# Adjacency strips loaded and processed in pairs, four of sixteen steps of a batch transposed on VectorE, and another order of groups in the mean layer

**Profiler page.** The page is one execution under the profiler, slowest core; times in us unless marked ns, Lnnn a source line. Parts: engine busy times, 40 slices in busy tenths (PEclk is TensorE's granted clock), DMA queues, the critical chain, the costliest instruction groups (busy, mean ns, idle before and its releaser), DMA issues.

```text
span 1904.8 us, 26992 instructions
## 1 busy us (share of the span) xinstructions
PE 1826.8 (96%) x10056; PEld 754.4 (40%) x10056; DVE 1082.1 (57%) x1979; ACT 837.3 (44%) x1142; POOL 475.5 (25%) x1416
## 2 busy tenths in 40 slices
PE   5768999999999999999999999999999999999898
PEld 3333444334443444434443334433444334433332
DVE  7777455765466554665547654477546765463303
ACT  8863465225642355524554245532555235540000
POOL 3651233112330133311332124310243113330000
PEclk8999999999999999999999999999999999999999
DMA  9973698978989699996899978998798978968000
GB/s 309 340 241 119 214 304 270 402 260 259 314 280 416 214 288 296 305 397 216 283 291 340 349 237 285 298 364 312 234 294 277 409 236 278 296 209 339 1 1 11
DMA packets 385460, 513.81 MB, mean 270 GB/s; under 512 B 47282, under 2 KB 309554, under 8 KB 370994
## 3 DMA queue, kind: packets, MB, share of 16 engines
q1 hardware_dynamic: 352930, 394.50, 64.1%
q10 hardware_dynamic: 32400, 117.59, 15.3%
HBM read 390.40 MB, written 121.63 MB: 269 GB/s over the span
## 4 chain that ended last, share of the span: by engine, by line
PE 86%; DVE 7%; issue 2%; ACT 2%; POOL 2%; DMA 0%; DVEq 0%; POOLq 0%
PE pacc L784 57%; PE unit L702 11%; PE kacc L728 10%; PE unit L715 3%; PE pacc L761 2%; PE pacc L754 2%; PE pacc L737 1%; DVE stat L646 1%; DVE xb L628 1%; DVE tmp L627 1%; DVE xb L629 1%; DVE tmp L625 1%; DVE nat L601 0%; ACT uT L444 0%; DVE tmp L544 0%
## 5 line engine op out<-in xcount | busy, mean ns | idle before, releaser
L784 PE MATMUL pacc<-aT,stat 128*64 128x512 f32 x5120 | 1167.0, 598 | 6.3 <-issue 5.0
L784 PEld LDWEIGHTS pacc<-aT,stat 128*64 128x64 f32 x5120 | 345.5, 137 | 664.2 <-issue 660.2
L601 DVE TENSOR_TENSOR nat<-nat,col 128x1024 f32<-128x1024 f32 x224 | 264.6, 1221 | 209.6 <-ACT col L476 208.6
L608 DVE SCALAR_TENSOR_TENSOR nat<-nat,unit 128x1024 f32<-128x1024 f32 x228 | 269.3, 1218 | 174.9 <-ACT unit L486 174.7
L486 ACT ACTIVATE unit<-unit 128x1024 f32<-128x1024 f32 x246 | 238.2, 1008 | 292.3 <-PE unit L715 292.3
L476 ACT ACTIVATE col<-unit 128x1024 f32<-128x1024 f32 x224 | 217.4, 1021 | 268.7 <-PE unit L702 268.2
L411 POOL TENSOR_TENSOR tiny<-kdeg 128x1 f32<-128x1 f32 x128 | 36.5, 285 | 1009.9 <-DVE nat L608 973.7
L702 PE MATMUL unit<-ident,col 128*128 128x128 f32 x1968 | 248.2, 279 | 16.1 <-DVE aT L608 6.8
L702 PEld LDWEIGHTS unit<-ident,col 128*128 128x128 f32 x1968 | 217.1, 142 | 102.9 <-DVE nat L608 50.2
L461 ACT ACTIVATE nat<-nat 128x1024 f32<-128x1024 f32 x230 | 240.8, 1055 | 0.2 <-DMA nat<-in_adj 0.2
L728 PE MATMUL kacc<-nat,xs 128*64 128x512 f32 x920 | 219.2, 597 | 5.2 <-POOL xs L427 5.2
(11 more groups left out here) (99 smaller groups left out, 1150.4 us busy)
## 6 DMA issues: line engine op xcount, KB each, us to landing
col<-in_adj SPq DMA_DIRECT2D x256, 512.0 KB, 8.7
nat<-in_adj SPq DMA_DIRECT2D x230, 512.0 KB, 5.6
turned_adj<-col ACTq DMA_DIRECT2D x224, 512.0 KB, 7.8
aT<-turned_adj SPq DMA_DIRECT2D x56, 2048.0 KB, 15.2
aT<-in_adj SPq DMA_DIRECT2D x26, 512.0 KB, 8.5
xb<-in_x SPq DMA_DIRECT2D x8, 512.0 KB, 10.1
out<-xb SPq DMA_DIRECT2D x16, 256.0 KB, 10.3
aT<-in_L_gnn_U ACTq DMA_DIRECT2D x1, 128.0 KB, 3.1
```

The source lines that it names most:

```text
L601: nc.vector.tensor_tensor(rows, rows, turned_rows, ALU.add).then_inc(sum_ready, 1)
L608: nc.vector.scalar_tensor_tensor(rows, rows, 1.0, unit_pair(k, u)[:, :], ALU.mult, ALU.mult, accum_out=kdeg[:, u // 2, u % 2:u % 2 + 1]).t ...
L784: mm = nc.tensor.matmul(pacc[g][e * C:(e + 1) * C, :], rows[:, t, :], tiles_of(aT[:, t, g * PAIR:(g + 1) * PAIR], e), start=(first and t = ...
```

**Old kernel.**

| quantity | value |
|---|---|
| time, median of 3 | 1912.78 us (1905.65 to 1913.06) |
| profiled execution: own time, span | 1906.57 us, 1904.8 us |
| TensorE busy | 1826.8 us (96%) |
| VectorE busy | 1082.1 us (57%) |
| ScalarE busy | 837.3 us (44%) |
| GpSimd busy | 475.5 us (25%) |
| DMA | 513.81 MB, 385460 packets, mean 270 GB/s |
| TensorE share of the chain that ended last | 86% |
| granted TensorE clock, mean | 0.989 |

**Task.**

```python
h = relu(layernorm(x));  x = x + similarity_layer(h, adj, U, w_scale)
#   K = 0.5 * (adj + adj^T) * sigmoid(U @ U^T);  d = rsqrt(K.sum(-1));  w_scale * (d K d) @ h
h = relu(layernorm(x));  x = x + mean_layer(h, adj)
#   A = adj + I;  (A @ h) / A.sum(-1)
h = relu(layernorm(x));  x = x + three_graph_convolutions(h, adj, Wm, Ws, b)
#   H = adj @ (H @ Wm^T) + H @ Ws^T + b, three times, relu after the first two
h = relu(layernorm(x));  x = x + messages(h, adj)
#   (adj / clip(adj.sum(-1), 1)) @ h
```

**Change tried.** Strips are handled in pairs. A run is now two units, the same half of the columns' length for two neighbouring strips, so that an ordinary load of columns has pieces of 256 floats in memory in place of 128. In four of the sixteen runs of a batch (runs 4, 7, 10 and 13, batches 1 to 7) the columns are loaded in blocks of 32 x 32, in eight transfers with pieces of 32 floats, and VectorE's 32 x 32 block transpose writes the turned unit directly. These units need no transposes on TensorE and no copy on ScalarE. GpSimd makes the degrees of two strips at once, on 128x2 tiles in 13 steps, in place of 9 steps and a last one for each strip. The products of two strips stand together, later than before. The ring of rows grows from six to eight units; to make room `yT` and `tmp` go, and `hT` takes their place, with new waits ahead of the folds. The mean layer's second quarter has three groups in place of four, so its first half is finished one group earlier, and the steps behind the mean layer are in another order. The logits no longer wait for the turned copy.

```diff
--- before.py
+++ after.py
@@ -19,11 +19,19 @@
...
+UNITS, STRIPS, RUNS = 32, 16, 16
+
+
+NAT, COL, TURNED = 8, 4, 2
 HEAD_COL = COL + TURNED
-TILES_AHEAD = NAT // 2
-UNITS, STRIPS = 32, 16
-HEAD_LAG = 4
+
+
+TILES_AHEAD = 6
+IN_TILES = STRIPS - TILES_AHEAD
+KPROD_LAG = (8, 9)
+
+VECTOR_RUNS = (4, 7, 10, 13)
...
+EARLY = [(0, m) for m in range(4)] + [(1, m) for m in range(3)] + [(0, m) for m in range(4, 8)] \
+    + [(1, m) for m in range(3, 8)]
...
 FOLLOW = {
-    MEAN: [("fold", 0, 11), ("rows", 0, 12), ("norm", 0, 12), ("fold", 1, 15), ("product", 2, 15), ("rows", 1, 15),
-           ("strip", 0, 15), ("turn", 0, 15), ("stores", 0, 15), ("product", 1, 15), ("adds", 0, 15), ("msg", 0, 15),
-           ("logits", 0, 15), ("self", 0, 15), ("norm", 1, 15), ("mults", 0, 15), ("turn", 1, 18), ("msg", 1, 19),
+    MEAN: [("fold", 0, 10), ("rows", 0, 11), ("norm", 0, 11), ("fold", 1, 15), ("strip", 0, 15), ("rows", 1, 15),
+           ("turn", 0, 15), ("stores", 0, 15), ("product", 0, 15), ("msg", 0, 15), ("logits", 0, 15), ("self", 0, 15),
+           ("norm", 1, 15), ("adds", 0, 15), ("mults", 0, 15), ("turn", 1, 18), ("msg", 1, 19), ("product", 1, 19),
            ("self", 1, 19)],
     CONV0: [("relu", 0, 11), ("msg", 0, 12), ("self", 0, 15), ("relu", 1, 15), ("msg", 1, 17), ("self", 1, 18)],
     CONV1: [("relu", 0, 11), ("msg", 0, 12), ("self", 0, 15), ("relu", 1, 15), ("msg", 1, 17), ("self", 1, 18)],
...
-SECOND_STRIP_AT = [-1, 5] + STRIP_AT[2:]
+SECOND_STRIP_AT = [-1, 8] + STRIP_AT[2:]
 IN_FOLLOW = 2
-XNORM_AT = (1, 28)
-LAST_KPROD_AT = 67
+KPROD_AFTER = 7
+XNORM_AT = (1, 4)
 COEF_AT = 67
-K_FOLD_AT, K_ROWS_AT, K_NORM_AT = 68, 69, (69, 78)
+K_FOLD_AT, K_ROWS_AT, K_NORM_AT = 68, 69, (69, 74)
...
                 if i != follows:
                     behind[first + at] += both("turned", k, i) + both("store", k, i)
                     behind[first + at + 2] += both("add", k, i) + both("sim", k, i) + both("mult", k, i)
-                if i and i - 1 not in (follows - 2, follows - 1):
-                    behind[first + at + 3].append(("kprod", k, i - 1))
-            behind[first + LAST_KPROD_AT].append(("kprod", k, STRIPS - 1))
+                if i % 2 and i > 1:
+                    behind[first + at + KPROD_AFTER] += [("kprod", k, i - 1), ("kprod", k, i)]
...
-            for n, (g, m) in enumerate(BY_ROWS if p == MESSAGES else PLAIN):
+            for n, (g, m) in enumerate({MEAN: EARLY, MESSAGES: BY_ROWS}.get(p, PLAIN)):
...
+        order.append(("x", k))
+        for r in range(2):
+            order += [("col", k, r), ("nat", k, 2 * r), ("nat", k, 2 * r + 1)]
+        order += fills + outs[:1] + [("nat", k, 4), ("nat", k, 5), ("col", k, 2)] + outs[1:]
+        for r in range(3, RUNS):
+            order += [("col", k, r), ("nat", k, 2 * r), ("nat", k, 2 * r + 1)]
...
+    def strip_of(u):
+        return u // 4 * 2 + u % 2
+
+    def half_of(u):
+        return u // 2 % 2
+
+    def on_vector(k, u):
+        return k > 0 and u // 2 in VECTOR_RUNS
+
+
+    turned_n = {s[1:]: n + 1 for n, s in enumerate(s for s in steps if s[0] == "turned" and not on_vector(*s[1:]))}
+    flipped_n = {s[1:]: n + 1 for n, s in enumerate(s for s in steps if s[0] == "turned" and on_vector(*s[1:]))}
...
+        def scratch(g):
+            return hT[:, g, :].rearrange("p (t c) -> p t c", c=C)
...
+                    if on_vector(k, 2 * r):
+                        for a in range(4):
+                            for e in range(2):
+                                o = (2 * j + e) * P + a * 32
+                                to = col[a * 32:(a + 1) * 32, s + e, :].rearrange("r (g q) -> r g q", q=32)
+                                sp.dma_start(to, adj[k, h * PAIR:(h + 1) * PAIR, o:o + 32]
+                                             .rearrange("(g r) q -> r g q", r=32)).then_inc(col_loaded[s], 16)
+                    else:
+                        for q in range(2):
+                            o = h * PAIR + q * CHUNK
+                            sp.dma_start(col[:, s + q, :].rearrange("p (t m) -> p t m", m=2 * P),
+                                         adj[k, o:o + CHUNK, 2 * j * P:2 * (j + 1) * P]
+                                         .rearrange("(t p) m -> p t m", p=P)).then_inc(col_loaded[s], 16)
...
+            def degree(k, j):
+
+                pairs = k * STRIPS // 2 + j
...
+                if 2 * j % H == 0:
+                    pool.wait_ge(hk_ready, k * 2 + 2 * j // H + 1)
+                then(nc.gpsimd.tensor_tensor(d, p, r, ALU.mult))
+                assert count[0] == pairs * 13 + 13
+                for i in (2 * j, 2 * j + 1):
+                    if pairs:
+                        pool.wait_ge(k_used, k * STRIPS + i - 1)
+                    nc.gpsimd.tensor_scalar(xs[:, i % 2, :], hk[:, i, :], dcol[:, i:i + 1], None, ALU.mult)\
+                        .then_inc(dh_ready, 1)
...
+                    if p == MEAN and b:
+                        act.wait_ge(x_final, (b - 1) * 2 + g + 1)
+                    if p == MEAN and b + 1 < B:
+                        act.wait_ge(hk_ready, (b + 1) * 2 + g + 1)
+                    if p == MESSAGES and b + 1 < B:
+                        act.wait_ge(norm_ready, norm_n["norm", b + 1, K_PRODUCT, g])
+                    if p == K_PRODUCT and b:
+                        act.wait_ge(norm_ready, norm_n["norm", b - 1, CONV2, g])
...
                     dve.wait_ge(hk_ready, k * 2 + g + 1)
+                elif name == "turned":
+                    _, k, u = step
+                    if not on_vector(k, u):
+                        continue
+                    s = col_slot(k, u // 2)
+                    dve.wait_ge(col_loaded[s], 16 * col_count(k, u // 2))
+                    turned_slot_free(dve, k, u)
+                    nc.vector.transpose(turned_to(k, u), col[:, s + u % 2, :]).then_inc(flipped, 1)
...
                     mm.then_inc(weights_turned, 1)
                 elif name == "turned":
                     _, k, u = step
+                    if on_vector(k, u):
+                        continue
                     unit_pair_free(in_pair[step])
-                    s = col_slot(k, u)
-                    pe.wait_ge(col_loaded[s], 16 * col_count(k, u))
-                    for j in range(H):
-                        mm = nc.tensor.transpose(unit_pair(k, u)[:, j * P:(j + 1) * P],
-                                                 col[:, s, j * P:(j + 1) * P], ident[:, :])
+                    s = col_slot(k, u // 2)
+                    pe.wait_ge(col_loaded[s], 16 * col_count(k, u // 2))
+                    blocks = col[:, s:s + 2, :].rearrange("p s (t e m) -> p e (s t) m", e=2, m=P)
+                    for t in range(H):
+                        mm = nc.tensor.transpose(unit_pair(k, u)[:, t * P:(t + 1) * P], blocks[:, u % 2, t, :],
+                                                 ident[:, :])
                     mm.then_inc(strip_turned, 1)
                 elif name == "sim":
                     _, k, u = step
...
-                    pe.wait_ge(turned_ready, n + 1)
-                    i, h = u // 2, u % 2
...
+                    unit_pair_free(in_pair[step])
```

More of the change, by code:

```diff
@@ L75, in schedule @@
             head.append(("xscale", 0, 1))
-        done = u - 1 - HEAD_LAG
-        if done >= 0 and done % 2 == 0:
-            head.append(("kprod", 0, done // 2))
+        head += [("kprod", 0, i) for i in range(STRIPS) if i // 2 * 4 + KPROD_LAG[i % 2] == u]
     head += [("add", 0, UNITS - 1), ("sim", 0, UNITS - 1), ("mult", 0, UNITS - 1), ("coef", 0)]
-    head += [("kprod", 0, i) for i in range(STRIPS) if 2 * i + 1 + HEAD_LAG > UNITS - 1]
+    head += [("kprod", 0, i) for i in range(STRIPS) if i // 2 * 4 + KPROD_LAG[i % 2] > UNITS - 1]
     head += [("fold", 0, K_PRODUCT, g) for g in range(2)]
@@ L129, in transfers @@
     order = []
-    for u in range(UNITS):
-        order += [("col", 0, u), ("nat", 0, u)]
-        if u == 0:
+    for r in range(RUNS):
+        order += [("col", 0, r), ("nat", 0, 2 * r), ("nat", 0, 2 * r + 1)]
+        if r == 0:
             order.append(("x", 0))
-        if 4 <= u < 10:
-            order.append(("weight", 0, u - 4))
+        if 2 <= r < 5:
+            order += [("weight", 0, 2 * r - 4), ("weight", 0, 2 * r - 3)]
     for k in range(1, batches + 1):
@@ L178, in graph_stack @@
     for s in steps:
-        if s[0] in ("turned", "sim"):
+        if s[0] == "sim" or s[0] == "turned" and not on_vector(*s[1:]):
             in_pair[s], held[pair_of(*s[1:])] = held[pair_of(*s[1:])], s
@@ L182, in graph_stack, with in_ring @@
             in_pair[s], held[WEIGHTS_PAIR] = held[WEIGHTS_PAIR], s
-    IN_TILES = UNITS - NAT
-    def in_tile(k, u):
-        return k == 0 and u < IN_TILES
+    def in_ring(k, u):
+        return k > 0 or u // 2 > IN_TILES + 1
     def nat_slot(k, u):
@@ L193, in nat_count, with col_slot, col_moves, col_count @@
     def nat_count(k, u):
[L194 to L199, removed]
-        s = col_slot(k, u)
```

(159 more changed lines are left out.)

94 lines of the change are left out of this document (39 added, 55 removed).

**After the run.**

| | before | after |
|---|---|---|
| time, median of 4, compared together | 1909.22 us (1905.44 to 1913.06) | 1842.12 us (1838.57 to 1843.5) |
| span of the profiled execution | 1904.8 us | 1841.5 us |
| TensorE busy | 1826.8 us | 1775.2 us |
| VectorE busy | 1082.1 us | 1137.5 us |
| ScalarE busy | 837.3 us | 783.0 us |

What follows compares the result with a forecast made beforehand. The prediction took TensorE to bound the kernel where the change acts, busy 217.77 of 220 us. It summed 1913 - 53 (transposes) + 8 (late loads, hT waits) - 4 (head, mean layer) = 1864 us, range 1838 to 1905.

Steps and rivals of the forecast that it cites:

- main term: On TensorE in batches 1 to 7: 28 runs of 16 transposes removed, 1.89 us each, together 53 us off the time.
- costs nothing directly: On VectorE: 56 added transposes at an estimated 1.22 us, ten us per batch, fit in spare time.
- about 200 of 213 us per batch: DMA's need per batch after the change, with small pieces added; said to be under what the head sustains.
- 88 us to spare in 220: VectorE in the steady part, busy 132 of 220 us: the idle time said to take its added transposes.
- The slower ending: DMA: scattered 128-byte reads cost 40 ns, not 18; kernel ends near 1970 us; chance of slower 0.11.
- the late loads that the forecast feared: Loads made late by DMA's small pieces; charged 8 us together with new waits on the shared hT.
- the small rest of the sum: Beside the 53 us: plus 8 us for late loads and hT waits, minus 4 us for head and mean layer.
- the credit of 4: 4 us gained from a head with fewer pieces and the reordered mean layer.
- the charge of 8: 8 us lost to late loads and the new waits on the shared hT.
- the stated range: The whole kernel's time after the change: 1838 to 1905 us around a forecast of 1864 us.
- the first term: The 53 us that 28 runs of transposes taken off TensorE were to save.

**Why the prediction was right in its direction and its main term, and too small in its gain.**

**The main cause.** In each of seven batches four of sixteen runs of transposes leave TensorE, which is busy for about 99% of the steady part. The forecast priced a run at 1.89 us and the 28 runs at 53 us. Put alone into the kernel before, this part took the span from 1904.8 to 1853.6 us, 51 of the 63.3 us that the spans differ by (51 us by the medians too, 1911.8 to 1860.7), and a steady batch from 227.7 to 220.1 us, where four runs cost 7.56. Taken out of the changed kernel it gave back 59 us (1842.1 to 1901.3 us), 6 more than its price; what these 6 are is not shown. This step was right.

**VectorE's cost.** The forecast said 1.22 us for a unit's transpose (measured: 1.23) and that it costs nothing directly. As made, it costs nothing that shows: the gain per batch is all of TensorE's 7.6 us. But VectorE isn't spare for that: with each transpose done twice, 67 us more of VectorE's busy time, the kernel took 1879.2 us, 37 more. "88 us to spare in 220" was the wrong measure: TensorE's wait for VectorE's product with the similarity grew from 12.2 to 28.6 us, and its wait for ScalarE's relu, which in turn had waited for VectorE's transposes, from 0.8 to 13.2. The Trainium skill (VectorE: DVE Perf Modes, The three transpose paths) says that VectorE's transpose gives independent 32 x 32 blocks only; this case agrees in that the loads put the blocks in their places, in pieces of 32 floats.

**DMA.** The forecast put a 128-byte piece at 18 ns and a 512-byte piece that goes at 33, and saw DMA at about 200 of 213 us per batch. Its share after was 0.93 as forecast, about 205 us of a batch of 220, against 0.88 of 227.7 = 200 before; the forecast had taken its stretch of 220 us for the batch before. Its price was high: at 18 and 33 ns the small pieces alone come to 2236 us more engine time, and in the kernel before with VectorE's part alone they took 1225. With the small pieces switched on and the transposes left on TensorE the kernel took 1903.5 us against 1901.3 with large ones, no measurable difference. The slower ending, 128-byte reads at 40 ns and a kernel near 1970 us, did not happen. The Trainium skill (DMA: Bandwidth & Descriptors, Specifications) wants 512 bytes or more for the full rate of a transfer. The runs agree that small pieces take more of the engines' time, 0.90 against 0.85 of them busy from 400 to 840 us, and that with TensorE making all transposes they cost no time. In the changed kernel the late loads that the forecast feared do show: ScalarE waits 122.3 us for rows, 0.2 before, and DMA has 9% of the chain that ended last, 0% before.

**The step that failed is the small rest of the sum.** The forecast charged 8 us for late loads and for the waits on the shared `hT`, and credited 4 us for the head and the reordered mean layer, a net loss of 4. Measured, the rest is a net gain of 12.1 us: the span of VectorE's part alone was 1853.6 us, that of the whole change 1841.5. (By the ratios to before, 0.9728 and 0.9641, it is about 17 us: the profiled execution of VectorE's part alone was its fastest, the other three had spans of 1858.2 to 1859.0.) It has three parts. With everything but the mean layer's order the span was 1858.9 us: up to the last addition of batch 0, at 357.5 and 364.8 us, that is 7.3 us ahead of VectorE's part alone, and behind that, 12.6 us worse. The order then gives 17.4 us. So the credit of 4 should have been 24.7, and the charge of 8 should have been 12.6; how that 12.6 divides into late loads, waits on the shared `hT` and other waits no run shows. The trace of before had the larger one in sight: TensorE waited 17.3 us for VectorE's copy of the messages, just ahead of the self products, and the new order brings that to 4.0. The copy stood behind two adds of the next batch's units on VectorE, and now stands ahead of them, and the second half's copy is covered by a product on TensorE. The 63.3 us are then -51.2 + 5.3 - 17.4, with the pairs and all that goes with them at 12.6 - 7.3 = +5.3, which is not clear of the spread of the executions; the order's 17.4, 19 by the medians, is. That the total of 1842 us lies in the stated range owes more to the first term than to these two, both of them too small.

**What stays open.** Loading and working the strips in pairs brings a wait of TensorE before transposes for VectorE's product with the similarity: 12.2 us with the whole change, 14.6 with the mean layer's old order, 13.8 with no transposes on VectorE, and 2.2 in the kernel before with VectorE's part alone. So it comes with the pairs and what goes with them, and not with VectorE's transposes or the order. Late rows alone do not explain it either: with no transposes on VectorE ScalarE waits 21.6 us for rows in place of 122.3, and TensorE's wait is no shorter. Whether the place of the products makes it was tried by moving them one group earlier; the kernel took 1869.9 us, that wait was 14.0 us, and another, for GpSimd's scaled rows, grew from 2.9 to 29.4. What makes it is not settled. Nor is it settled which part of the pairs speeds up the head: TensorE's wait for GpSimd there fell from 18.4 to 2.9 us, but paired loads, the longer ring and the shared degrees were not tried one by one.

**What to carry to other kernels.**

Where one engine was busy for 99% of the steady part, work taken from it came back at its full price, 51 us of 53. What has to be shown is that no other engine and not DMA becomes the pace. For an engine in a chain of steps its busy share doesn't show that: look at the waits that pass through it, or double its part once. Before pricing an unimportant-looking reordering at a few microseconds, read the bottleneck's own waits: each one that recurs in every batch is a term of the sum, and the diff either removes it or doesn't.

**What the runs showed of the hardware.**

VectorE's 32 x 32 block transpose of 128x1024 float32 takes 1.23 us, as long as its add of the same shape (1.22), so two units take 2.46 us; on TensorE two units take 1.9 us, and a copy of 1.02 us on ScalarE for each comes on top. Smaller pieces were cheap when the bytes stayed the same: cutting pieces of 1024 bytes to 128 made 203392 more packets and took 1199 us more of the time of 16 engines, 5.9 ns for each one added; cutting 512 to 128 took 7.0 ns for each. The kernel before with VectorE's part alone ran with DMA at 0.96 of its 16 engines over 440 us, at 311 GB/s, and TensorE was still busy for 434.9 of these 440 us.
